# A 16-batch audio tower kernel on one core: the front's query scaling on ScalarE, and the passage from local attention to experts re-ordered

## The diff under test

In the front the mask of the padding row is no longer multiplied into the factors of two norms, so that the last row of each batch's second tile keeps its own norm. The scaling of the queries goes from VectorE to ScalarE, with `q_bias` scaled once ahead by the same factor (one more instruction in `fold_weights`). In the passage from local attention to the experts the whole steps are taken apart into their pieces, and pieces of both stages are interleaved on TensorE, ScalarE and VectorE; GELU's table is loaded before the first copy of the experts, and the roots of the last three batches (LATE3) go from ahead of the experts' first step into their third, with a table load before and after them.

```diff
--- before.py
+++ after.py
@@ -25,7 +25,7 @@
...
 STEPS_TO_ABS = 8
-STEPS_TO_FOLDED = 18
+STEPS_TO_FOLDED = 19
 NEG = -1e30
...
@@ -292,7 +292,8 @@
...
             st.step(v.tensor_tensor(k_bias[D:P], psum[D:P, QK_BANK, 0:1], w("k_b")[D:P], ALU.add))
-            folded = st.step(v.tensor_tensor(v_bias[:], psum[:, V_BANK, 0:D], w("v_b"), ALU.add))
+            st.link(v.tensor_tensor(v_bias[:], psum[:, V_BANK, 0:D], w("v_b"), ALU.add))
+            folded = st.step(v.tensor_scalar(q_bias[:], q_bias[:], -(DK ** -0.5), None, ALU.mult))
             assert folded == STEPS_TO_FOLDED
...
@@ -396,15 +397,15 @@
...
-            def row_norm(name, eps, masked):
+            def row_norm(name, eps):
...
                 return {
-                    "eps": eps, "masked": masked,
+                    "eps": eps,
                     "parts": sb(ctx, f"{name}_parts", [P, 2, TT, 6]), "moments": sb(ctx, f"{name}_moments", [P, 2, TT, 2]),
...
                     "has_var": Signal(f"{name}_has_var"), "has_rstd": Signal(f"{name}_has_rstd", 2),
-                    "moment_steps": sem(f"{name}_moment_steps"), "apply_steps": sem(f"{name}_apply_steps"),
+                    "moment_steps": sem(f"{name}_moment_steps"),
                 }
...
@@ -426,17 +427,14 @@
...
             def norm_apply(dve, norm, b, u, rows, into, signal):
-                st = Steps(dve, norm["apply_steps"], 1, b)
                 dve.wait_ge(norm["has_rstd"].sem, norm["has_rstd"].done(b))
-                if norm["masked"]:
-                    st.link(nc.vector.tensor_tensor(norm["rstd"][:, u], norm["rstd"][:, u], w("pad_mask"), ALU.mult))
                 for t in range(TT):
...
-            tok_norm, conv_norm = row_norm("tok_ln", small_eps[:, 0:1], False), row_norm("conv_ln", small_eps[:, 0:1], True)
-            qkv_norm = row_norm("qkv_ln", small_eps[:, 1:2], True)
+            tok_norm, conv_norm = row_norm("tok_ln", small_eps[:, 0:1]), row_norm("conv_ln", small_eps[:, 0:1])
+            qkv_norm = row_norm("qkv_ln", small_eps[:, 1:2])
             norms = [tok_norm, conv_norm, qkv_norm]
...
@@ -544,6 +542,8 @@
...
                                          ACT.Identity, bias=k_bias[D:P]).then_inc(at["k_sb"].sem, 1)
+                            a.activation(QT[:, bass.ds((b - 2) * ROWS, ROWS)], psum[0:D, QK_BANK, 0:ROWS],
+                                         ACT.Identity, bias=q_bias[:], scale=-(DK ** -0.5)).then_inc(at["q_sb"].sem, 1)
                         if there(1):
...
@@ -605,8 +605,6 @@
...
                         after(dve, "qkv", b)
-                        v.tensor_scalar(QT[:, bass.ds(b * ROWS, ROWS)], psum[0:D, QK_BANK, 0:ROWS],
-                                        q_bias[:], -(DK ** -0.5), ALU.add, ALU.mult).then_inc(at["q_sb"].sem, 1)
                         v.tensor_tensor(seq_rows(V, b), two_tiles(psum[:, V_BANK, 0:TT * D]),
...
@@ -1437,7 +1435,7 @@
...
                         heads(b - 1, 1 - u)
-                return step
+                return step, transpose_heads, rows_out
...
@@ -1573,7 +1571,7 @@
...
                         normalised(b + 3, 1 - u)
-                return step
+                return step, biased, sums, added, measured, scaled_heads
...
@@ -1675,29 +1673,36 @@
...
-                return step
+                return step, transpose_x, logits, transpose_c, hidden, spread
...
-                def step(b, u, there):
+                def step(b, u, there, late_rows=None):
                     if there(0):
-                        after(act, "cT", b)
-                        after(act, "rows", b, 2)
-                        a.activation(cTh[0:CE, u], psum[0:CE, C_BANK, 0:ROWS], ACT.Copy).then_inc(at["cT_sb"].sem, 1)
+                        keep_c(b, u)
                     if there(2):
-                        after(act, "xT", b + 2)
-                        after(act, "hidden", b + 2, 2)
-                        a.activation(xT[0:D, u], psum[0:D, X_BANK, 0:ROWS], ACT.Copy).then_inc(at["xT_sb"].sem, 1)
+                        keep_x(b + 2, u)
                     if there(0):
-                        after(act, "hidden", b)
-                        for c in range(EP):
-                            last = a.activation(Hd[:, u, c], psum[:, HIDDEN_BANK + c // 2, (c % 2) * ROWS:(c % 2 + 1) * ROWS],
-                                                ACT.Gelu, bias=w("b1")[:, c:c + 1])
-                        last.then_inc(at["gelu"].sem, 1)
+                        gelus(b, u)
+                    if late_rows:
+                        a.preload_act_table_set("natural_log_exp_and_others")
+                        row_roots(act, 5, late_rows)
+                        a.preload_act_table_set("gelu_and_others")
                     if there(2):
-                        after(act, "ranked", b + 2)
-                        a.activation(lead[:, u], lead[:, u], ACT.Tanh, scale=0.5).then_inc(at["led"].sem, 1)
+                        lead_tanh(b + 2, u)
+
+                def keep_c(b, u):
+                    after(act, "cT", b)
+                    after(act, "rows", b, 2)
+                    a.activation(cTh[0:CE, u], psum[0:CE, C_BANK, 0:ROWS], ACT.Copy).then_inc(at["cT_sb"].sem, 1)
+
+                def gelus(b, u):
+                    after(act, "hidden", b)
+                    for c in range(EP):
+                        last = a.activation(Hd[:, u, c], psum[:, HIDDEN_BANK + c // 2, (c % 2) * ROWS:(c % 2 + 1) * ROWS],
+                                            ACT.Gelu, bias=w("b1")[:, c:c + 1])
+                    last.then_inc(at["gelu"].sem, 1)
...
@@ -1707,7 +1712,7 @@
...
                     a.activation(lead[:, u], lead[:, u], ACT.Tanh, scale=0.5).then_inc(at["led"].sem, 1)
-                return step, keep_x, lead_tanh
+                return step, keep_c, keep_x, gelus, lead_tanh
...
@@ -1850,7 +1855,8 @@
...
                 ffn, ffn_scores, ffn_transposed, ffn_attended, ffn_rows = ffn_tensor(pe)
-                win, moe = win_tensor(pe), moe_tensor(pe)
+                win, win_transposed, win_rows = win_tensor(pe)
+                moe, moe_x, moe_logits, moe_c, moe_hidden, moe_spread = moe_tensor(pe)
                 fold_small()
...
@@ -1886,11 +1892,19 @@
...
                 pe.wait_ge(moe_ready, 1)
-                alone(moe, -3, -1)
+                moe_x(0, 0)
+                moe_logits(0, 0)
                 alone(win, B, B + 1)
-                alone(moe, -1, 0)
-                alone(win, B + 1, B + 2)
-                alone(moe, 0, 2)
+                moe_x(1, 1)
+                moe_logits(1, 1)
+                win_transposed(B - 1, 1, False)
+                moe_hidden(0, 0)
+                moe_x(2, 0)
+                moe_logits(2, 0)
+                win_rows(B - 1, 1)
+                moe_c(0, 0)
+                moe_spread(0, 0)
+                alone(moe, 1, 2)
                 turns(pe, moe, 2, B - 4)
...
@@ -1900,7 +1914,7 @@
...
                 win = win_scalar(act)
-                moe, moe_x, moe_tanh = moe_scalar(act)
+                moe, moe_c, moe_x, moe_gelus, moe_tanh = moe_scalar(act)
                 alone(attn, -2, 2)
...
@@ -1927,16 +1941,21 @@
...
                 alone(win, B - 1, B)
+                a.preload_act_table_set("gelu_and_others")
                 moe_x(0, 0)
...
                 alone(win, B + 1, B + 2)
-                row_roots(act, 5, LATE3)
-                a.preload_act_table_set("gelu_and_others")
-                alone(moe, 0, 2)
-                turns(act, moe, 2, B - 4)
+                moe_x(2, 0)
+                moe_gelus(0, 0)
+                moe_c(0, 0)
+                moe_tanh(2, 0)
+                alone(moe, 1, 2)
+                moe(2, 0, lambda k: True, LATE3)
+                alone(moe, 3, 4)
+                turns(act, moe, 4, B - 4)
                 alone(moe, B - 4, B + 1)
...
@@ -1962,7 +1981,7 @@
...
                 ffn, ffn_prepare, ffn_norm, ffn_top, ffn_sums, ffn_attention, ffn_ow, ffn_added, ffn_measured = ffn_vector(dve)
-                win = win_vector(dve)
+                win, win_biased, win_sums, win_added, win_measured, win_heads = win_vector(dve)
                 moe, moe_prepare, moe_choose, moe_ranked, moe_norm = moe_vector(dve)
...
@@ -2026,20 +2045,28 @@
...
                 variances(dve, EARLY3, 2 * B - 3)
-                alone(win, B - 1, B)
+                win_biased(B - 1, 1)
                 row_factors(dve, st, 4, EARLY3)
                 moe_norm(0, 0)
+                win_sums(B - 2, 0)
+                win_heads(B - 2, 0)
                 moe_norm(1, 1)
-                alone(win, B, B + 1)
+                win_added(B - 3, 1)
+                win_measured(B - 3, 1)
+                win_sums(B - 1, 1)
                 moe_ranked(0, 0)
+                win_added(B - 2, 0)
+                win_measured(B - 2, 0)
+                win_heads(B - 1, 1)
                 moe_ranked(1, 1)
...
                 moe_choose(0, 0)
-                alone(win, B + 1, B + 2)
```

(6 more changed lines are left out.)

## What the kernel has to compute

```python
h = tok(x)                                  # patches @ W + b, norm, gamma, beta
h = h + attn(layernorm(h))                  # L0: conv of 5 taps, norm, q k v, causal attention with distance decay
h = h + slices(layernorm(h))                # L0: softmax over 64 slices in 8 heads, attention between slices
h = h + window(layernorm(h))                # L1: attention inside windows of 64 rows, relative bias
h = h + experts(layernorm(h))               # L1: top 2 of 8 experts, exact GELU
# inside attn, the part that the change touches:
hid = norm(low + sqrt_beta**2 * high + x)   # eps 1e-12, ln_w, ln_b
q, k, v = hid @ q_w.T + q_b, hid @ k_w.T + k_b, hid @ v_w.T + v_b
scores = q @ k.T / sqrt(8)                  # causal mask: no row looks at a later one
...
# experts:
out = tokens                                # tokens are the normed rows
for e in range(8):
    out = out + combine[:, e:e+1] * (gelu(tokens @ w1[e] + b1[e]) @ w2[e] + b2[e])
```

## The kernel as it stood

| what | value |
|---|---|
| time, median of 3 runs | 900.73 us (899.12 to 901.83) |
| the profiled execution | 898.46 us, its span 896.5 us |
| mean granted clock of TensorE | 0.921 of full speed |
| TensorE (PE) busy | 715.3 us, 80% of the span |
| VectorE (DVE) busy | 711.0 us, 79% |
| ScalarE (ACT) busy | 577.3 us, 64% |
| GpSimd (POOL) busy | 115.4 us, 13% |
| 45 to 60 us (front): PE, DVE, ACT busy | 12.57, 12.17, 8.17 us; clock 1.00 |
| 766 to 800 us (passage to the experts): PE, DVE, ACT busy | 24.41, 21.94, 16.22 us; clock 0.70 |

### Profiler output for the unedited kernel

The page is one execution under the profiler, slowest core; times in us unless marked ns, Lnnn a source line. Parts: engine busy times, 40 slices in busy tenths (PEclk is TensorE's granted clock), DMA queues, the critical chain, the costliest instruction groups (busy, mean ns, idle before and its releaser), DMA issues.

```text
span 896.5 us, 18003 instructions
## 1 busy us (share of the span) xinstructions
PE 715.3 (80%) x5372; PEld 582.9 (65%) x5382; DVE 711.0 (79%) x2286; ACT 577.3 (64%) x1349; POOL 115.4 (13%) x115
## 2 busy tenths in 40 slices
PE   7888873787667777777767999999868989778787
PEld 5766563676666666667655767677656666657676
DVE  5788678889999999999965777777658888666774
ACT  2555366789999999999843566566536666543332
POOL 2111200000000000000003111111116556200000
PEclk8999985788998899999889999999979999779998
DMA  4305000001000000000111000000000000000001
GB/s 155 129 23 200 3 8 6 2 7 9 7 7 7 7 6 6 6 6 3 21 39 36 1 1 0 0 0 0 1 1 1 0 0 1 1 1 1 0 0 48
DMA packets 55670, 16.80 MB, mean 19 GB/s; under 512 B 51344, under 2 KB 53520, under 8 KB 54864
## 3 DMA queue, kind: packets, MB, share of 16 engines
q1 hardware_dynamic: 55632, 16.34, 7.8%
HBM read 6.89 MB, written 1.05 MB: 9 GB/s over the span
## 4 chain that ended last, share of the span: by engine, by line
DVE 36%; PE 25%; issue 14%; ACT 9%; POOL 2%; DVEq 1%; ACTq 0%; POOLq 0%
DVE Ex L909 8%; DVE S L900 3%; PE psum L739 3%; PE psum L1658 3%; DVE S L943 3%; PE psum L711 3%; DVE least L930 2%; DVE Z L927 2%; DVE Wn L1248 2%; DVE wtop L1247 2%; PE psum L1383 2%; PE psum L1094 2%; PE psum L1098 2%; DVE Ex L919 2%; PE psum L1402 2%
## 5 line engine op out<-in xcount | busy, mean ns | idle before, releaser
L711 PE MATMUL psum<-QK,Qd 128*128 (+12 forms) x512 | 99.5, 351 | 34.1 <-DVE top L900 34.1
L711 PEld LDWEIGHTS psum<-QK,Qd 128*128 128x128 f32 x512 | 91.7, 229 | 46.7 <-DVE top L900 30.4
L739 PE MATMUL psum<-PT,Vm 128*128 128x128 f32 (+1 forms) x512 | 97.9, 349 | 10.6 <-issue 5.9
L1223 POOL TENSOR_TENSOR Wn<-Wn,winv 128x1024 f32<-128x1024 f32 x16 | 30.4, 1901 | 492.8 <-DVE winv L1258 492.8
L739 PEld LDWEIGHTS psum<-PT,Vm 128*128 128x128 f32 x512 | 81.1, 205 | 17.8 <-issue 8.9
L808 ACT ACTIVATE Ex<-S,top 128x256 f32<-128x256 f32 (+15 forms) x256 | 80.0, 396 | 17.0 <-DVE top L900 16.8
L818 ACT ACTIVATE Ex<-Ex,scale 128x256 f32<-128x256 f32 (+15 forms) x256 | 78.1, 399 | 11.3 <-DVE Ex L919 11.3
L900 DVE CUSTOM_DVE_ANT_0 S<-psum,causal 128x256 f32<-128x256 f32 (+15 forms) x256 | 61.2, 296 | 24.0 <-PE psum L711 17.0
L909 DVE TENSOR_TENSOR_SCAN Ex<-tables_sb,Ex 128x2176 f32<-128x2176 f32 x16 | 75.0, 4686 | 1.8 <-ACT Ex L808 1.8
L723 PE MATMUL psum<-W,S 128*128 128x128 f32 x384 | 56.5, 306 | 3.5 <-DVE S L943 2.2
L723 PEld LDWEIGHTS psum<-W,S 128*128 128x128 f32 x384 | 51.1, 162 | 5.7 <-DVE S L943 2.6
(11 more groups left out here) (280 smaller groups left out, 1727.9 us busy)
## 6 DMA issues: line engine op xcount, KB each, us to landing
tables_sb<-tables SPq DMA_DIRECT2D x1, 2176.0 KB, 8.3
chunks<-x_chunks SPq DMA_DIRECT2D x16, 128.5 KB, 2.1
Qd<-S SPq DMA_DIRECT2D x2, 1024.0 KB, 4.9
Vm<-S SPq DMA_DIRECT2D x2, 1024.0 KB, 4.6
Qd<-QK SPq DMA_DIRECT2D x128, 8.0 KB
W<-weights SPq DMA_DIRECT2D x1, 1842.0 KB, 12.6
Vm<-V SPq DMA_DIRECT2D x32, 32.0 KB, 2.3
out<-h_all SPq DMA_DIRECT2D x1, 768.0 KB, 3.9
```

The source lines that it names most:

```text
L711: last = t_.matmul(psum[:, (u * NB + n) % 2, at:at + SPAN[j]], Qd[:, u, j].rearrange("p h q -> p (h q)"), QK[:, bass.ds(b * ROWS, SPAN[j]) ...
L739: last = t_.matmul(psum[:, 6 + u, kb * P:ROWS], vm[kb], mine, start=(h == 0 and kb == 0), stop=(h == H - 1 and kb == 0), skip_group_check= ...
```

## Expected

The prediction took VectorE to set the front's pace, with TensorE nearly tied after the change. From 900.7 us it took 8.5 for the front and 2.0 for the passage, giving 890.2 us, range 885.5 to 895.5.

## On the chip

Faster: a run takes 1.5% less time than it did.

The changed kernel took 886.68 us (median of 4 runs, 885.97 to 887.28), beside 901.14 us for the kernel before (4 runs, 899.12 to 901.83). The ratio is 0.9851, with a 95% interval of 0.9833 to 0.9868, so by the ratio 13.4 us of 901 are gone, between 12 and 15; the bare medians differ by 14.5 us. Run again beside other runs of the kernel before (900.62 us), it took 887.43 us (4 runs, 885.72 to 892.37), a ratio of 0.9866 (0.9838 to 0.9895).

The account below looks back on a forecast made before the run.

Parts of the forecast that it names:

- VectorE paces the front, and TensorE follows with little slack: Front loop: VectorE's step 5.78 us falls to 4.93, TensorE's own is 4.83; counted as 0.7 us saved a step.
- the way in which the time might have stayed where it was: Front: query scaling on ScalarE holds back TensorE's q, k, v product in 16 steps by as much as VectorE saves.
- The sum for the front, 8.5 us: Front: 7.0 us over ten loop steps, some 1.5 in the six behind, almost nothing ahead.
- The passage, 2.0 us: Passage to the experts: VectorE's 1.79 us root wait goes, local-attention work fills waits, late rows take part back; 2.0 us.
- the last local-attention rows, placed behind the experts' first hidden product, take something back: Passage: the last batch's added rows stand behind that product, taking back part of the gain; no separate size given.
- The forecast's strongest way to no gain: Passage rows wait for a lower-clock hidden product, front scaling delays q, k, v: about 902 us; within 0.3% 0.06, slower 0.04.
- the clock is the whole of the passage's gain: Passage, an experiment's theory: gain mostly from TensorE's clock returning sooner; fills would save 2.5 to 4 us, about 897.5 us.
- the late roots cost nothing in the experts' third step: Experts' third step: late roots and two table loads land where ScalarE has slack, costing nothing.

## Afterwards

### Why the time fell by 13 us, and what the prediction of 890.2 us had right and wrong

**The main cause is the front, where VectorE set the pace and lost about 0.7 us of work in each step.** With the front changed alone the kernel took 888.2 us beside 899.4 us. With the passage to the experts changed alone it took 897.7 us beside the same 899.4. By the ratios of the runs that is 12.0 us for the front (10.3 to 13.8) and 3.1 us for the passage (1.5 to 4.6), by the bare medians 11.2 and 1.7 us; the front is four fifths of the gain or more.

**That VectorE paces the front, and TensorE follows with little slack: right.** Nine steps of the loop took 50.82 us before and 44.61 us after, 0.69 us a step; the forecast was 0.7. VectorE waited for no other engine in the loop, before or after. With only the query scaling put back on VectorE the nine steps took 48.05 us, so the scaling is worth 0.38 us a step and the two masks the other 0.31. The masks had been counted at 0.45 us. Part of the difference is the pause of VectorE at the turn of the loop, which grew from 0.40 to 0.56 us once there was no small product behind it, 0.08 us a step. TensorE came close to being the limit, as forecast, and did not become it: its wait for VectorE's normed rows fell from 6.8 us to 1.8 us in eight steps of the loop. ScalarE took the scaling at 0.47 us a batch without holding up q, k and v, which was the way in which the time might have stayed where it was.

**The sum for the front, 8.5 us: right for the code, and too small for the time.** Two pairs of executions, old front and new front, can be compared at the same granted clock (the share of TensorE's full clock) in the first steps, 10 to 32 us. Counted from the first token rows to the end of the front, the old one took 97.66 us and the new one 88.82 us at a clock of 0.84, and 96.41 and 87.60 us at 0.92: 8.8 us in both pairs. In the pair at 0.84, 7.6 us of it had come by the last loop step (66.44 against 74.03 us). The forecast was 7.0 for the loop and almost nothing ahead of it, and 1.5 in the six steps behind; those gave 1.25 us, and VectorE waits there for ScalarE's roots, as forecast (2.7 us before, 3.0 us after). The front changed alone measured 11.2 us by the medians, and 10.3 at least by the interval; that is more than 8.8. In its profile 0.7 us came from token rows that arrived earlier, at 8.27 and not 8.98 us, and 1.2 us came in the first steps, where its clock was 0.92 and not 0.84. Neither needs the change: the kernel with the old front and TensorE kept busy in the passage also had its first token rows at 8.32 us and a clock of 0.92, and of two executions of the changed kernel one had them at 8.87 us and the other at 10.87 us. The profiled execution with the front changed alone (889.5 us) was in the end 9.0 us faster than the profiled one of the kernel before (898.5 us). Where the medians' other 2 us come from, these runs do not show.

**The passage, 2.0 us: about right in size, and the traces bear out the mechanism, while the whole time could not resolve it.** Changed alone the passage is worth 1.5 to 4.6 us. The forecast had VectorE gain its 1.79 us wait for the late roots and lose a part to the last local-attention rows. With the roots put back in their old place the wait came back, 2.07 us of it. From the last batches' variances to the experts' third weighted product that kernel took 19.6 us at a granted clock of 0.83; three executions with the roots late took 17.2 to 17.3 us at 0.79 and 0.80. The kernel before took 18.4 us there at 0.92, and the changed one in its first profile 16.4 us at 0.90. So the late roots are worth some 2 us in that stretch. The kernel with the roots put back still took 886.8 us, no more than with the roots late (886.7 and 887.4 us). Differences of 2 us lie inside the intervals of these times, so whether these 2 us reach the end of the kernel stays open.

**That the last local-attention rows, placed behind the experts' first hidden product, take something back: right wherever the product ran slowly.** At the full clock it took 1.89 us, and VectorE added the rows at 782.42 us with no wait. In the four other profiles with the changed order VectorE waited for these rows: 1.35 us where the product took 3.22 us, 2.58 us where it took 3.62 us, 1.32 us with the query scaling put back, and 1.09 us with the late roots put back. The forecast's strongest way to no gain was this wait together with a scaling that holds back q, k and v; the wait was real, and too small to undo the rest.

**What the forecast left out of the passage is how far TensorE's clock moves it.** From the last local-attention maximum to the experts' third weighted product the old passage took 39.5 and 39.3 us, both at a granted clock of 0.69 (over 33 us from that maximum). The changed one took 34.9 us at 0.84, 37.3 us at 0.74 (twice) and 40.2 us at 0.59. One group of 32 products in it takes 1.42 us at the full level and 2.39 us at the lower one. The first profile of the changed kernel seemed to give the passage 5 us; that was one favourable execution. Whether the changed order itself raises the clock, these few executions do not show.

**That the clock is the whole of the passage's gain: not borne out.** With products added on TensorE in the waits of the old passage, which raised the clock there to 0.79, the kernel took 898.9 us beside 899.4, ratio 0.9993 (0.9979 to 1.0007). Its passage was 38.4 us, still 1.1 us longer than the changed one at 0.74. The interleaving of steps does not explain that by itself: in the one pair with like clocks the old order took 20.0 us up to the last batches' variances, at 0.67, and the changed one 21.3 us, at 0.68. So the traces put the gain behind the variances, where the wait for the roots was. A last part may lie at the end of the kernel, where the same code took 3.8 us in the five profiles with the changed passage and 4.4 to 5.2 us in the three with the old one, as the lower clock set in before or after the last products. Whether that belongs to the change is not shown, and how the 3 us divide stays open.

**That the late roots cost nothing in the experts' third step: right.** Two table loads of 1.28 us each and the two roots take ScalarE from 798.17 to 801.21 us. In the step before, it had waited 2.20 us there for VectorE, so its next work, the tanh of the leads, began only some 0.9 us late (801.22 us, its input ready at 800.31), and nothing behind waited for it. The next weighted product came after 6.20 us; with the roots out of that step, in the kernel that had them put back, it came after 6.21 us.

**The time: 886.7 us against 890.2 forecast, inside the range of 885.5 to 895.5.** The term that was too small is the front as it shows in the time, 11 to 12 us and not 8.5; the code itself gave 8.8.

The Trainium skill, "TensorE: Matmul & The Clock Gate", Part 1, says that the window in which activity is counted runs free of the kernel, so that the same kernel sees other numbers of slow matmuls at its start from run to run. The traces agree: from 10 to 32 us the granted clock was 0.92 in one execution of the changed kernel and 0.84 in another. The passage, far from the start, varied too: the same code ran at 0.59, 0.74 and 0.84.

The Trainium skill, "ScalarE: Activation LUTs", section "Table sets: the hidden batching unit", says that ln followed by exp needs one load, as one set holds both. The kernel before loaded a table ahead of each (at 788.48 and 792.47 us, 1.28 us each). The changed one names the set by hand and has one load ahead of the pair (798.17 us). So the trace agrees only where the set is named.

### What to carry to other kernels

Find the engine that paces a software-pipelined loop by the start-to-start times of its own instructions, and take small instructions off it: a product of 128x2 numbers cost 0.15 us busy and up to 0.34 us of pace, and 16 batches pay it each time. Before trusting the split of a gain between stages, look at a second execution: here the same code of one passage took 34.9 and 37.3 us, and the parts measured alone gave another split than the first profile. To judge a wait of 2 us, compare the stretch between two events in executions with a like granted clock: putting such a wait back lengthened its stretch by 2.3 us, while whole times with intervals of about 2 us to either side could not show it.

### What was not expected of the hardware

TensorE's granted clock makes stages of unchanged code longer or shorter by 2 to 3 us between executions. From the attention's last scan to the last local maximum the code was the same in the kernel before and in the changed one, and took 343.5 us at a granted clock of 0.96 and 346.7 us at 0.95; with the late roots put back, in a part of the kernel that lies behind that stretch, it took 343.4 us at 0.96. All eight profiled executions, of these kernels and of those with a part changed, fit: three at 0.96 took 343.4 to 344.4 us, five at 0.95 took 346.0 to 346.7 us.

A table load of ScalarE took 1.28 us; it began 0.01 us after the last GELU had ended (796.62 + 1.54 = 798.16 us), and the logarithm 0.01 us after the load (798.17 + 1.28 = 799.45, at 799.46). The Trainium skill, "ScalarE: Activation LUTs", section "What ACT_TABLE_LOAD costs", gives 1283 ns for the load and some 1380 ns more for a drain. The first agrees, and the second is not to be seen in this trace.
